# Graph attention on one core: blocks of x moved to GpSimd's queue, statistics and deviations moved against the projection

## The chip, the cores and the metric

The kernel runs on one core of a Trainium2 chip. The metric is the device time of one execution in microseconds (us). A core has five engines that run their own instruction streams and meet only at semaphores: PE (TensorE, matmuls; PEld is its weight load), DVE (VectorE), ACT (ScalarE), POOL (GpSimd) and SP (SyncE, here only a queue that issues transfers). Transfers between HBM and the on-chip memory are issued by SP, ACT or POOL and run on 16 DMA engines that all of them share.

## The reference

One layer of a graph attention network over N = 8192 nodes with 256 features, in float32:

```python
h = jnp.maximum(_layernorm(x, axis=-1), 0.0)          # per node, eps 1e-5
hp = h @ W1 + b1                                      # 8192 x 256, projected rows
e = leaky_relu((hp @ a1)[:, None] + (hp @ a2)[None, :] + b2, 0.2)
attention = softmax(where(adj > 0, e, -1e12), axis=1)  # 8192 x 8192
out = x + elu(attention @ hp)
```

`adj` is int32, 8192 x 8192 (268 MB), symmetric, with ones on the diagonal and about 4 others in a row: nearly all of its entries are zero. `x` is 8.4 MB.

## The kernel before

The kernel reads the whole of `adj` once, finds in it the columns that any row of a group of 8 rows has set, and then gathers only those projected rows from a table in HBM. Work goes in 64 steps (one per tile of 128 rows), and each step has 4 **transfers** of `adj`, 1 MB each (`CHUNKS = 4`), so there are 256 transfers, counted by n.

For each transfer SP issues the load into a ring of 5 buffers (L423, `ADJ_RING`); ACT turns it into signs in bf16 (`take_signs`, L475, a ring of 4); PE packs 8 rows into one number with 4 matmuls (`add_signs`, L587). After every second step DVE takes the largest numbers (`take_top`, L765), lists them and turns them into indices; POOL gathers the rows (L458, 512 gathers of 128 rows), and DVE, ACT and PE make the softmax weights and the weighted sums (L828 to L867), and ACT stores the tiles. The gathers begin some steps behind the reading and then run beside it to the end.

Beside the first 8 steps (`HEAD = 8`, 32 transfers) runs the **projection**, which the change touches. x comes in 16 **blocks** of 512 nodes (`BLOCK * BATCH` = 4 tiles, 512 KB, `load_x`, L402), the projected rows are made in 32 batches of 256 nodes, one beside each transfer:

- DVE `take_stats(m)` (L676, L680): mean and variance of block m; needs the block to have landed.
- ACT `deviations(m)` (L488): square root of the variances of block m.
- DVE `norm(n)` (L688, L694): reciprocal (once a block) and the normed batch n.
- PE `turn(n)` (L554): transposes batch n. ACT `rectify(n)` (L483): ReLU out of PSUM.
- PE `project(n)` (L565): the product with W1 and with two further columns W1 a1 and W1 a2, which DVE puts into `w_ext` at the start (L910 to L914).
- DVE `take_rows(n)` (L704, L708): adds the bias, out of PSUM. POOL stores them to the table in HBM (L446).

All orders are written out by hand, and each engine runs its list strictly in order. In the head, transfer n means for PE `add_signs(n)`, `project(n)`, `turn(n + 2)`; for ACT `take_signs(n)`, `rectify(n + 1)` and, at odd n, `deviations((n + 5) / 2)`; for DVE `norm(n + 3)`, `take_rows(n)` and, at even n, `take_stats(n / 2 + 3)`. Every 8 transfers DVE has two `take_top` between `norm` and `take_rows`, and a short listing (L772, L775) behind it. `project(n)` waits until `take_rows(n - 1)` has read PSUM; `take_signs(n)` waits for its transfer and for a free buffer of signs; SP's load n waits for `take_signs(n - 5)`. SP loads x block n / 2 + 3 ahead of transfer n. Four semaphores `x_in` serve the blocks in turn.

Of the kernel before, what the change touches and what calls it, by code (L numbers as in the profile page):

```python
# [6 lines left out]
ALU = mybir.AluOpType  # L7
# [24 lines left out]
S1 = D + 1  # L32
# [8 lines left out]
BATCH = 2  # L41
BATCHES = TILES // BATCH
BLOCK = 2
BLOCKS = BATCHES // BLOCK
H_RING = 8

# [76 lines left out]
def gat_kernel(nc, x, adj, W1, b1, a1, a2, b2, out):  # L123
# [13 lines left out]
    with ctx:  # L137
# [113 lines left out]
        logits_order = sem("logits_order")  # L251
        finish_order = sem("finish_order")
        x_in = [sem(f"x_in{i}") for i in range(4)]
        params_in = sem("params_in")
        ident_ready = sem("ident_ready")
        pool_consts = sem("pool_consts")
        scaled_ready = sem("scaled_ready")
# [59 lines left out]

        block = ctx.enter_context(nc.Block())

        def general_loads(sp):  # L320
# [77 lines left out]
        @block.sync  # L398
        def _(sp):

            def load_x(m):
                sp.dma_start(x_sb[:, m * BLOCK * BATCH:(m + 1) * BLOCK * BATCH, :], x_block[m]).then_inc(x_in[m % 4], 16)  # L402

            load_x(0)
            sp.dma_start(w_ext[:, 0:KD, 0:D], W1.rearrange("(k p) f -> p k f", p=P)).then_inc(params_in, 16)
            sp.dma_start(w_ext[:, KD, 0:D], b1.rearrange("(o f) -> o f", o=1).broadcast_to([P, D])).then_inc(params_in, 16)
            sp.dma_start(b2_col[:, :], b2.broadcast_to([P, 1])).then_inc(params_in, 16)
            sp.dma_start(a_rows[:, 0, :], a1.rearrange("(o f) -> o f", o=1).broadcast_to([P, D])).then_inc(params_in, 16)
            sp.dma_start(a_rows[:, 1, :], a2.rearrange("(o f) -> o f", o=1).broadcast_to([P, D])).then_inc(params_in, 16)
            for m in range(1, 3):  # L410
                load_x(m)
            for k, u in enumerate(unit_of_step):
                for c in range(CHUNKS):
                    n = k * CHUNKS + c
                    if n % 2 == 0 and n // 2 + 3 < BLOCKS:

                        if n // 2 >= 1:
                            sp.wait_ge(x_in[(n // 2 - 1) % 4], 16 * ((n // 2 - 1) // 4 + 1))
                        load_x(n // 2 + 3)
                    row_block, col, _ = u.chunk(k - u.first, c)  # L420
                    if n >= ADJ_RING:
                        sp.wait_ge(signs_done, n - ADJ_RING + 1)
                    sp.dma_start(adj_sb[:, n % ADJ_RING, :, :], adj_v[u.tile0 + row_block][col // (2 * PIECE)])\  # L423
                        .then_inc(adj_in[n % ADJ_RING], 16)

            sp.wait_ge(flag_ready, 1)
            needed = sp.value_load(flag[0:1, 0:1], min_val=0, max_val=1)
            with sp.If(needed != 0):
                general_loads(sp)
            sp.nop()  # L430

        @block.gpsimd
        def _(pool):
            pool.memset(ident[:, :], 0.0).then_inc(ident_ready, 1)
            pool.wait_ge(ident_ready, 1)
# [3 lines left out]
            pool.iota(column_low[:, :], pattern=[[0, PIECE // D], [1, D]], base=0, channel_multiplier=0)\  # L439
                .then_inc(pool_consts, 1)  # L440
            pool.memset(unwritten, 0.0)
            pool.memset(weights[:, :, :, :], 0.0).then_inc(pool_consts, 1)

            for m in range(BATCHES):
                pool.wait_ge(h_read, m + 1)
                pool.dma_start(table_batch[m], h_sb[m % H_RING][:, :, 0:ROW]).then_inc(table_stored[m % H_RING], 16)  # L446

# [21 lines left out]
        def _(act):  # L469
# [21 lines left out]
            def rectify_beside(n):  # L491

                if n + 1 < BATCHES:
                    rectify(n + 1)
                if n == 0:
                    deviations(2)
                elif n % 2 == 1 and (n + 5) // 2 < BLOCKS:
                    deviations((n + 5) // 2)

# [45 lines left out]
        def _(pe):  # L545
# [12 lines left out]
            def project(m):  # L558
                q = m % 2
                pe.wait_ge(acts_t_ready, m + 1)  # L560
                if m >= 1:
                    pe.wait_ge(h_read, m)
# [108 lines left out]
        def _(dve):  # L671

            def take_stats(m):
                dve.wait_ge(x_in[m % 4], 16 * (m // 4) + 16)
                for i in range(BLOCK * BATCH):
# [35 lines left out]
            def project_beside(n):  # L711
# [3 lines left out]
                if n % (2 * CHUNKS) == 2 * CHUNKS - 1:  # L715
                    for k in (n // CHUNKS - 1, n // CHUNKS):
                        take_top(k, unit_of_step[k])
                take_rows(n)
                if n % 2 == 0 and n // 2 + 3 < BLOCKS:
                    take_stats(n // 2 + 3)  # L720

            def end_projection(setup):
# [172 lines left out]
            norm(0)  # L895
            norm(1)
            dve.wait_ge(ident_ready, 2)
            setup.link(nc.vector.tensor_tensor(
# [10 lines left out]
            for c, a in ((S2, 1), (S1, 0)):  # L909
# [3 lines left out]
                setup.link(nc.vector.reduce_sum(w_ext[:, :, c], product, AX))  # L913
            setup.link(nc.vector.tensor_tensor(bias_ext[:, S1:S1 + 1], bias_ext[:, S1:S1 + 1], b2_col[:, :], ALU.add))  # L914

            take_stats(1)
            take_stats(2)
# [84 lines left out]
```

## Time and profile before

| what | value |
|---|---|
| runs before | 935.04, 924.73 and 934.2 us; median 934.2 |
| the profiled execution | 931.1 us, of which the span of the core is 929.3 |
| mean granted TensorE clock | 0.876 |
| busy share of the span | PE 72%, ACT 64%, POOL 59%, DVE 55% |
| moved by DMA | 337.11 MB, mean 363 GB/s; q1 (SP's) 277.50 MB, q0 (POOL's) 50.57 MB |
| rate in 40 slices of 23.2 us | slices 1 to 7: 304 310 378 345 353 364 343; then mostly 380 to 410; the last three 111 68 47 |
| transfers of adj, to landing | 12.5 us median (256) |

The profile is of one execution. Rows of the chain of waits name what held the end up; rows of the timeline give start, length, engine, line, operation, and in brackets how long the engine had stood idle and what released it. The windows give busy time by engine for a stretch, with the granted clock, the DMA engines' busy share and the rate.

### The profile page before, as it was taken

What the parts mean: (1) busy time and instruction counts of PE and PEld (TensorE: products, weight loads), DVE (VectorE), ACT (ScalarE), POOL (GpSimd) and SP (SyncE); (2) the same over time, 40 slices, a digit from 0 to 9 for tenths busy, and PEclk for the clock granted to TensorE, in tenths of its full rate; (3) what the DMA queues carried; (4) which work ended last, traced back from release to release, by engine and by line L of the source; (5) the groups of instructions that cost most, each with busy time, mean ns of one, the idle gap of its engine ahead of it and who ended that gap; (6) DMA issues with size and microseconds to landing.
All of it is one profiled execution on the core that took longest, in us unless ns stands there. A gap on an engine that the chain in (4) does not pass through costs nothing.

```text
span 929.3 us, 10284 instructions
## 1 busy us (share of the span) xinstructions
PE 671.5 (72%) x2654; PEld 398.0 (43%) x2654; DVE 510.0 (55%) x2272; ACT 593.9 (64%) x498; POOL 548.1 (59%) x557
## 2 busy tenths in 40 slices
PE   1688788557768858777876778768778687777674
PEld 0456556124434534343533544335344445344363
DVE  7666775722474446533564156465655375766652
ACT  0556558766667766866777677677668577566411
POOL 2111112277737773777557772777777777777762
PEclk9999999778797979887977898799989897889777
DMA  8899999999999999999999999999999999999321
GB/s 304 310 378 345 353 364 343 410 399 402 359 394 400 401 402 406 409 400 401 405 410 402 401 378 417 401 401 375 405 390 388 402 382 404 380 403 359 111 68 47
DMA packets 82570, 337.11 MB, mean 363 GB/s; under 512 B 16438, under 2 KB 37498, under 8 KB 49744
## 3 DMA queue, kind: packets, MB, share of 16 engines
q1 hardware_dynamic: 46160, 277.50, 76.4%
q0 software_dynamic: 27136, 50.57, 15.3%
q10 hardware_dynamic: 9216, 8.39, 2.6%
q8 instruction: 21, 0.34, 0.1%
q14 instruction: 37, 0.30, 0.1%
HBM read 344.85 MB, written 16.81 MB: 389 GB/s over the span
## 4 chain that ended last, share of the span: by engine, by line
PE 26%; POOL 20%; DVE 19%; issue 18%; DMA 9%; ACT 6%; POOLq 1%; ACTq 0%; DVEq 0%
POOL gathered L458 20%; PE ps L627 12%; PE ps L587 9%; DVE winners L765 6%; ACT signs L475 6%; DMA adj_sb<-adj 5%; DMA gathered<-table,index 4%; PE ps L565 3%; DVE stats L676 2%; DVE remaining L775 2%; DVE shortlists L772 1%; DVE gathered L704 1%; DVE slots L772 1%; DVE exp_out L864 1%; POOLq L458 1%
## 5 line engine op out<-in xcount | busy, mean ns | idle before, releaser
L458 POOL DMA_INDIRECT gathered<-table,index x512 | 516.8, 1009 | 222.6 <-issue 153.5
L475 ACT ACTIVATE signs<-adj_sb,below 128x2048 bf16<-128x2048 int32 x256 | 505.0, 1997 | 90.5 <-DMA adj_sb<-adj 86.7
L587 PE MATMUL ps<-signs,scaled 128*128 128x512 bf16 (+2 forms) x1024 | 285.7, 426 | 93.2 <-ACT signs L475 93.2
L627 PE MATMUL ps<-gathered,weights 128*128 128x258 f32 x1024 | 268.5, 422 | 12.5 <-DVE weights L847 12.4
L627 PEld LDWEIGHTS ps<-gathered,weights 128*128 128x128 f32 x1024 | 217.2, 215 | 69.0 <-DVE weights L847 17.9
L587 PEld LDWEIGHTS ps<-signs,scaled 128*128 128x128 bf16 (+2 forms) x1024 | 102.0, 109 | 245.1 <-ACT signs L475 121.1
L765 DVE MAX8 winners<-ps 128x8 f32<-128x128 f32 x512 | 104.4, 279 | 93.4 <-PE ps L587 93.3
L576 PE MATMUL ps<-column,column_lhs 128*128 128x512 bf16 x128 | 49.2, 476 | 102.3 <-DVE winners L765 98.0
L828 DVE TENSOR_TENSOR logits<-s_spread,gathered 128x64 f32<-128x64 f32 x64 | 14.1, 221 | 183.8 <-DMA gathered<-table,index 183.6
L446 POOL DMA_DIRECT2D table<-gathered x32 | 23.5, 735 | 119.1 <-DVE s_cols L708 119.1
L510 ACT ACTIVATE relu_out<-ps,recip 128x256 f32<-128x256 f32 x64 | 29.9, 468 | 94.4 <-DVE recip L857 94.3
L502 ACT ACTIVATE exps<-logits,zero_col 128x64 f32<-128x64 f32 x64 | 21.8, 341 | 71.7 <-DVE logits L832 71.6
L576 PEld LDWEIGHTS ps<-column,column_lhs 128*128 128x128 bf16 x128 | 7.9, 102 | 136.1 <-DVE winners L765 130.8
L565 PE MATMUL ps<-w_ext,gathered 128*128 128x258 f32 x256 | 63.4, 391 | 0.3 <-DVE s_cols L708 0.2
L565 PEld LDWEIGHTS ps<-w_ext,gathered 128*128 128x128 f32 x256 | 49.0, 197 | 13.8 <-issue 5.4
L704 DVE TENSOR_TENSOR gathered<-ps,w_ext 128x516 f32<-128x516 f32 x32 | 22.1, 690 | 41.9 <-PE ps L565 41.9
L511 ACT ACTIVATE exp_out<-ps,zero_col,recip 128x256 f32<-128x256 f32 x64 | 35.7, 558 | 0.0
L483 ACT ACTIVATE gathered<-ps 128x512 f32<-128x512 f32 x32 | 18.8, 587 | 26.4 <-PE ps L554 26.4
L864 DVE SCALAR_TENSOR_TENSOR exp_out<-exp_out,x_sb 128x256 f32<-128x256 f32 x64 | 26.6, 415 | 13.9 <-DMA out<-result 12.2
L847 DVE SCALAR_TENSOR_TENSOR weights<-row_bit,exps 64x64 f32<-64x64 int32 x128 | 27.6, 215 | 11.5 <-ACT exps L502 9.1
L488 ACT ACTIVATE std<-mean_var,eps_col 128x4 f32<-128x4 f32 x16 | 4.8, 297 | 45.2 <-DVE mean_var L680 45.2
L772 DVE MAX8 shortlists<-remaining 128x8 f32<-128x128 f32 x96 | 28.3, 295 | 3.3
(96 smaller groups left out, 396.5 us busy)
## 6 DMA issues: line engine op xcount, KB each, us to landing
adj_sb<-adj SPq DMA_DIRECT2D x256, 1024.0 KB, 12.5
table<-gathered POOLq DMA_DIRECT2D x32, 257.0 KB, 8.1
x_sb<-x SPq DMA_DIRECT2D x16, 512.0 KB, 10.0
gathered<-table,index POOLq DMA_INDIRECT x512, 6.1
out<-result ACTq DMA_DIRECT2D x64, 128.0 KB
w_ext<-L_gnn_W SPq DMA_DIRECT2D x1, 256.0 KB, 3.8
bound<-L_gnn_a SPq DMA_DIRECT2D x2, 128.0 KB, 6.5
w_ext<-L_gnn_b SPq DMA_DIRECT2D x1, 128.0 KB, 3.9
```

Of the source, the lines that this page charges most:

```text
L458: pool.indirect_dma_start(out=gathered[:, t % RING, q, 0:ROW], out_offset=None, in_=table, in_offset=bass.IndirectOffsetOnAxis(ap=index[:, ...
L475: nc.scalar.activation(signs[:, n % SIGN_RING, :, :], adj_sb[:, n % ADJ_RING, :, :], ACT.Sign, bias=below[:, :]).then_inc(signs_done, 1)
L510: nc.scalar.activation(relu_out[:, q, :], out_ps[q][:, 0:D], ACT.Relu, scale=recip[:, q:q + 1])
L511: nc.scalar.activation(exp_out[:, q, :], out_ps[q][:, 0:D], ACT.Exp, bias=zero_col[:, :], scale=recip[:, q:q + 1]).then_inc(acts_done, 1)
L565: last = nc.tensor.matmul(h_ps[:, i, :], acts_t[:, q, k, i * P:(i + 1) * P], w_ext[:, k, :], start=(k == 0), stop=(k == KD - 1))
L576: nc.tensor.matmul(sums[k % 2][:, cols], column_lhs[:, kind, :], column[:, cols], start=True, stop=False)
L587: last = nc.tensor.matmul(sums[h][rows, cols], scaled[:, at, 0:u.groups], signs[:, n % SIGN_RING, h, cols], start=False, stop=(at == u.n - 1))
L627: last = nc.tensor.matmul(out_ps[q], weights[:, q, i, :], gathered[:, t % RING, i, :], start=(i == 0), stop=(i == PAIRS - 1))
L704: nc.vector.tensor_tensor(h_sb[ring], h_ps, bias_ext.rearrange("p (o f) -> p o f", o=1).broadcast_to([P, BATCH, WIDE]), ALU.add).then_inc( ...
L765: last = nc.vector.max(winners[:, k - u.first, s * 8:(s + 1) * 8], by_seg[:, s, :])
L772: picked = nc.vector.max(top[:, 8 * r:8 * r + 8], taken)
L864: nc.vector.scalar_tensor_tensor(exp_out[:, q, :], exp_out[:, q, :], 1.0, x_sb[:, t, :], ALU.min, ALU.add)\
```

## The change

The x blocks 3 to 15 are issued by POOL instead of SP: blocks 3 and 4 between POOL's start-up work, block m / 2 + 5 ahead of the table store of each even batch m. Blocks 0 to 2 get semaphores of their own. On DVE `take_stats` stands ahead of `take_rows` at even transfers. On ACT the `deviations` of a block come one transfer later: block n / 2 + 2 at even n, where it was block (n + 5) / 2 at odd n (block 2 stays at transfer 0). At the start `take_stats(1)` moves ahead of the identity and parameter work, and PE's first projection waits for a new semaphore, `params_ready`, which until then followed from the order on DVE and ACT.

```diff
--- before.py
+++ after.py
@@ -42,6 +42,7 @@
 BATCHES = TILES // BATCH
 BLOCK = 2
 BLOCKS = BATCHES // BLOCK
+X_FIRST = 3
 H_RING = 8
 
 
@@ -250,9 +251,11 @@
         s1_order = sem("s1_order")
         logits_order = sem("logits_order")
         finish_order = sem("finish_order")
+        x_first_in = [sem(f"x_first_in{i}") for i in range(X_FIRST)]
         x_in = [sem(f"x_in{i}") for i in range(4)]
         params_in = sem("params_in")
         ident_ready = sem("ident_ready")
+        params_ready = sem("params_ready")
         pool_consts = sem("pool_consts")
         scaled_ready = sem("scaled_ready")
         column_ready = sem("column_ready")
@@ -317,6 +320,11 @@
 
         block = ctx.enter_context(nc.Block())
 
+        def x_landed(m):
+            if m < X_FIRST:
+                return x_first_in[m], 16
+            return x_in[(m - X_FIRST) % 4], 16 * ((m - X_FIRST) // 4 + 1)
+
         def general_loads(sp):
             sp.wait_ge(g_s2, 1)
             sp.dma_start(s2_dram, s_rows[:, :]).then_inc(g_s2_stored, 16)
@@ -399,7 +407,8 @@
         def _(sp):
 
             def load_x(m):
-                sp.dma_start(x_sb[:, m * BLOCK * BATCH:(m + 1) * BLOCK * BATCH, :], x_block[m]).then_inc(x_in[m % 4], 16)
+                sp.dma_start(x_sb[:, m * BLOCK * BATCH:(m + 1) * BLOCK * BATCH, :], x_block[m])\
+                    .then_inc(x_landed(m)[0], 16)
 
             load_x(0)
             sp.dma_start(w_ext[:, 0:KD, 0:D], W1.rearrange("(k p) f -> p k f", p=P)).then_inc(params_in, 16)
@@ -407,16 +416,11 @@
             sp.dma_start(b2_col[:, :], b2.broadcast_to([P, 1])).then_inc(params_in, 16)
             sp.dma_start(a_rows[:, 0, :], a1.rearrange("(o f) -> o f", o=1).broadcast_to([P, D])).then_inc(params_in, 16)
             sp.dma_start(a_rows[:, 1, :], a2.rearrange("(o f) -> o f", o=1).broadcast_to([P, D])).then_inc(params_in, 16)
-            for m in range(1, 3):
+            for m in range(1, X_FIRST):
                 load_x(m)
             for k, u in enumerate(unit_of_step):
                 for c in range(CHUNKS):
                     n = k * CHUNKS + c
-                    if n % 2 == 0 and n // 2 + 3 < BLOCKS:
-
-                        if n // 2 >= 1:
-                            sp.wait_ge(x_in[(n // 2 - 1) % 4], 16 * ((n // 2 - 1) // 4 + 1))
-                        load_x(n // 2 + 3)
                     row_block, col, _ = u.chunk(k - u.first, c)
                     if n >= ADJ_RING:
                         sp.wait_ge(signs_done, n - ADJ_RING + 1)
@@ -431,6 +435,14 @@
 
         @block.gpsimd
         def _(pool):
+            def load_x(m):
+
+
+                if m >= X_FIRST + 4:
+                    pool.wait_ge(*x_landed(m - 4))
+                pool.dma_start(x_sb[:, m * BLOCK * BATCH:(m + 1) * BLOCK * BATCH, :], x_block[m])\
+                    .then_inc(x_landed(m)[0], 16)
+
             pool.memset(ident[:, :], 0.0).then_inc(ident_ready, 1)
             pool.wait_ge(ident_ready, 1)
             pool.affine_select(out=ident[:, :], in_=ident[:, :], compare_op=ALU.not_equal, fill=1.0, base=0,
@@ -438,10 +450,14 @@
             pool.iota(column_high[:, :], pattern=[[D, PIECE // D], [0, D]], base=0, channel_multiplier=0)
             pool.iota(column_low[:, :], pattern=[[0, PIECE // D], [1, D]], base=0, channel_multiplier=0)\
                 .then_inc(pool_consts, 1)
+            load_x(X_FIRST)
+            load_x(X_FIRST + 1)
             pool.memset(unwritten, 0.0)
             pool.memset(weights[:, :, :, :], 0.0).then_inc(pool_consts, 1)
 
             for m in range(BATCHES):
+                if m % 2 == 0 and m // 2 + X_FIRST + 2 < BLOCKS:
+                    load_x(m // 2 + X_FIRST + 2)
                 pool.wait_ge(h_read, m + 1)
                 pool.dma_start(table_batch[m], h_sb[m % H_RING][:, :, 0:ROW]).then_inc(table_stored[m % H_RING], 16)
 
@@ -492,10 +508,8 @@
 
                 if n + 1 < BATCHES:
                     rectify(n + 1)
-                if n == 0:
-                    deviations(2)
-                elif n % 2 == 1 and (n + 5) // 2 < BLOCKS:
-                    deviations((n + 5) // 2)
+                if n % 2 == 0 and (n + 4) // 2 < BLOCKS:
+                    deviations((n + 4) // 2)
 
             def exponents(t):
                 act.wait_ge(logits_ready, t + 1)
@@ -558,6 +572,8 @@
             def project(m):
                 q = m % 2
                 pe.wait_ge(acts_t_ready, m + 1)
+                if m == 0:
+                    pe.wait_ge(params_ready, 1)
                 if m >= 1:
                     pe.wait_ge(h_read, m)
                 for i in range(BATCH):
@@ -671,7 +687,7 @@
         def _(dve):
 
             def take_stats(m):
-                dve.wait_ge(x_in[m % 4], 16 * (m // 4) + 16)
+                dve.wait_ge(*x_landed(m))
                 for i in range(BLOCK * BATCH):
                     last = nc.vector.bn_stats(stats[:, m % 2, i, :], x_sb[:, m * BLOCK * BATCH + i, :])
                 last.then_inc(stats_order, 1)
@@ -715,9 +731,9 @@
                 if n % (2 * CHUNKS) == 2 * CHUNKS - 1:
                     for k in (n // CHUNKS - 1, n // CHUNKS):
                         take_top(k, unit_of_step[k])
-                take_rows(n)
                 if n % 2 == 0 and n // 2 + 3 < BLOCKS:
                     take_stats(n // 2 + 3)
+                take_rows(n)
 
             def end_projection(setup):
                 dve.wait_ge(h_read, BATCHES)
@@ -894,6 +910,7 @@
             take_stats(0)
             norm(0)
             norm(1)
+            take_stats(1)
             dve.wait_ge(ident_ready, 2)
             setup.link(nc.vector.tensor_tensor(
                 spread, ident[:, :].rearrange("p (g b) -> p g b", b=BITS),
@@ -911,9 +928,10 @@
                     product, w_ext[:, :, 0:D],
                     a_rows[:, a, :].rearrange("p (o f) -> p o f", o=1).broadcast_to([P, KD + 1, D]), ALU.mult))
                 setup.link(nc.vector.reduce_sum(w_ext[:, :, c], product, AX))
-            setup.link(nc.vector.tensor_tensor(bias_ext[:, S1:S1 + 1], bias_ext[:, S1:S1 + 1], b2_col[:, :], ALU.add))
-
-            take_stats(1)
+            nc.vector.tensor_tensor(bias_ext[:, S1:S1 + 1], bias_ext[:, S1:S1 + 1], b2_col[:, :], ALU.add)\
+                .then_inc(params_ready, 1)
+            dve.wait_ge(params_ready, 1)
+
             take_stats(2)
             norm(2)
             dve.wait_ge(pool_consts, 2)
```

DVE, transfers 2 and 3 (before). The L704 and L708 rows are `take_rows`, L694 `norm`, L676 and L680 `take_stats`.

```order
L694 TENSOR_SCALAR gathered<-x_sb,mean_var,rstd 128x256 [waits turned_ready]
L704 TENSOR_TENSOR gathered<-ps,w_ext 128x516 [waits h_ready]
L708 COPY s_cols<-gathered 128x4 [waits rows_order]
L676 BN_STATS stats<-x_sb 128x6 [waits x_in0]
L680 BN_AGGR mean_var<-stats 128x2 [waits stats_order]
L688 RECIPROCAL rstd<-std 128x4 [waits std_ready]
L694 TENSOR_SCALAR gathered<-x_sb,mean_var,rstd 128x256 [waits turned_ready,rstd_order]
```

The same place after the change: L720 and L724 are `take_rows`, L710 `norm`, L692 and L696 `take_stats`.

```order
L710 TENSOR_SCALAR gathered<-x_sb,mean_var,rstd 128x256 [waits turned_ready]
L692 BN_STATS stats<-x_sb 128x6 [waits x_in1]
L696 BN_AGGR mean_var<-stats 128x2 [waits stats_order]
L720 TENSOR_TENSOR gathered<-ps,w_ext 128x516 [waits h_ready]
L724 COPY s_cols<-gathered 128x4 [waits rows_order]
L704 RECIPROCAL rstd<-std 128x4 [waits std_ready]
L710 TENSOR_SCALAR gathered<-x_sb,mean_var,rstd 128x256 [waits turned_ready,rstd_order]
```

The statistics now stand ahead of the row that waits for the projection (`h_ready`), and the reciprocal behind it no longer follows statistics directly.

ACT at the start of the head (before), where L475 is `take_signs`, L483 `rectify`, L488 `deviations`:

```order
L475 ACTIVATE signs<-adj_sb,below 128x2048 [waits adj_in1]
L483 ACTIVATE gathered<-ps 128x512 [waits h_ready,turned_ready]
L488 ACTIVATE std<-mean_var,eps_col 128x4 [waits var_ready]
L475 ACTIVATE signs<-adj_sb,below 128x2048 [waits adj_in2]
L483 ACTIVATE gathered<-ps 128x512 [waits h_ready,turned_ready]
L475 ACTIVATE signs<-adj_sb,below 128x2048 [waits adj_in3]
```

The same place now (L491 `take_signs`, L499 `rectify`, L504 `deviations`):

```order
L491 ACTIVATE signs<-adj_sb,below 128x2048 [waits adj_in1]
L499 ACTIVATE gathered<-ps 128x512 [waits h_ready,turned_ready]
L491 ACTIVATE signs<-adj_sb,below 128x2048 [waits adj_in2]
L499 ACTIVATE gathered<-ps 128x512 [waits h_ready,turned_ready]
L504 ACTIVATE std<-mean_var,eps_col 128x4 [waits var_ready]
L491 ACTIVATE signs<-adj_sb,below 128x2048 [waits adj_in3]
```

The deviations of block 3 moved from behind transfer 1 to behind transfer 2.

POOL after the change, from its start-up work on (L443 is the new `load_x`, L462 the table store, which stood alone, 32 in a row, before):

```order
L451 IOTA column_low 128x1024
L443 DMA x_sb<-x 128x4x256 x2
L455 MEMSET gathered 128x2080
L456 MEMSET weights 128x2048
L443 DMA x_sb<-x 128x4x256
L462 DMA table<-gathered 128x2x257 [waits h_read] x2
L443 DMA x_sb<-x 128x4x256
L462 DMA table<-gathered 128x2x257 [waits h_read] x2
L443 DMA x_sb<-x 128x4x256 [waits x_in0]
```

Each block's load stands behind the store of the batch before it and so behind that batch's `take_rows`.

## Rows read from the trace of the kernel before

**Rows 1.** Windows: stretch, length, busy by engine, granted clock, DMA share, GB/s.

```profile
24.00:50.00 26.00, 18.35 (x84) 13.02 (x84) 15.53 (x59) 16.11 (x17) 3.21 (x4) 1.00 0.88 316
50.00:140.00 90.00, 71.73 (x346) 50.37 (x344) 66.01 (x260) 52.67 (x53) 15.23 (x21) 0.96 1.01 360
140.00:144.00 4.00, 2.79 (x14) 2.14 (x15) 1.17 (x4) 3.52 (x3) 0.72 (x1) 1.00 0.60 115
144.00:164.00 20.00, 18.96 (x93) 12.24 (x91) 12.20 (x45) 16.78 (x12) 4.35 (x6) 1.00 1.01 392
164.00:184.00 20.00, 9.54 (x30) 3.14 (x31) 14.62 (x62) 14.85 (x8) 5.27 (x6) 0.80 1.01 411
164.00:860.00 696.00, 514.14 (x1958) 288.31 (x1959) 362.80 (x1670) 487.00 (x388) 479.78 (x476) 0.86 1.01 396
```

**Rows 2.** Waits from 0 to 210 us: engine line <- releaser, us, times, longest.

```profile
ACT std L488 <- DVE mean_var L680: 45.2, 15, 16.3
ACT signs L475 <- DMA adj_sb<-adj: 8.2, 10, 1.8
```

**Rows 3.** Chain of waits, one pair of transfers: start us, us, what.

```profile
76.06 0.70 DVE gathered L704
...
76.96 1.32 DVE stats L676 x4
...
78.92 2.00 ACT signs L475
...
83.78 0.70 DVE gathered L704
```

**Rows 4.** Timeline of the same pair; in brackets the idle time before and its releaser.

```profile
76.06 0.69 DVE L704 TENSOR_TENSOR gathered<-ps,w_ext 128x516 f32<-128x516 f32 x1 [2.82 <-PE ps L565]
...
78.71 0.30 ACT L488 ACTIVATE std<-mean_var,eps_col 128x4 f32<-128x4 f32 x1 [1.62 <-DVE mean_var L680]
```

**Rows 5.** Chain of waits late in the head, where no block is left.

```profile
147.49 0.86 PE ps L587 x4
...
150.56 0.86 PE ps L587 x4
```

**Rows 6.** Timeline of DVE: `take_rows` of transfers 7, 8 and 15.

```profile
63.27 0.67 DVE L704 TENSOR_TENSOR gathered<-ps,w_ext 128x516 f32<-128x516 f32 x1
...
68.34 0.70 DVE L704 TENSOR_TENSOR gathered<-ps,w_ext 128x516 f32<-128x516 f32 x1 [1.21 <-PE ps L565]
...
98.04 0.67 DVE L704 TENSOR_TENSOR gathered<-ps,w_ext 128x516 f32<-128x516 f32 x1
```

**Rows 7.** Timeline of the start, 0 to 40 us.

```profile
13.93 0.29 DVE L898 TENSOR_TENSOR bound<-ident,powers 128x128 f32<-128x128 f32 x1 [2.60 <-POOL ident L436]
...
14.84 1.03 POOL L439 IOTA column_low<- 128x1024 int16 x1
...
20.16 1.87 PE L576 MATMUL ps<-column,column_lhs 128*128 128x512 bf16 x4 [4.24 <-DVE column L906]
...
24.01 0.16 DVE L914 TENSOR_TENSOR w_ext<-w_ext,b_col 128x1 f32<-128x1 f32 x1
...
30.47 3.07 PE L565 MATMUL ps<-w_ext,gathered 128*128 128x258 f32 x8
...
36.95 0.69 DVE L704 TENSOR_TENSOR gathered<-ps,w_ext 128x516 f32<-128x516 f32 x1
```

**Rows 8.** DMA issues from 60 to 130 us: KB each, median us to landing.

```profile
adj_sb<-adj SPq DMA_DIRECT2D x16, 1024.0 KB, 10.8
table<-gathered POOLq DMA_DIRECT2D x16, 257.0 KB, 8.4
x_sb<-x SPq DMA_DIRECT2D x6, 512.0 KB, 10.9
```

**Rows 9.** One line's instructions (L402), the 16 loads of x.

```profile
DMA to landing us min/median/max: 3.6/10.0/15.8
```

**Rows 10.** The page's groups of instructions: count, busy us, mean ns, idle before, releaser.

```profile
L446 POOL DMA_DIRECT2D table<-gathered x32 | 23.5, 735 | 119.1 <-DVE s_cols L708 119.1
```

## The prediction

> **What bounds the kernel now.** I read the windows first, because the share of busy time is a mean over stages. From 164 us to 860 us the DMA engines move 396 GB/s at a busy share of 1.01, and just before, with nothing but adj in flight for the most part, 411 [rows 1]. That long stage is at the rate of the transfers. The head is not: 316 GB/s from 24 to 50 us, 360 from 50 to 140, 115 for four microseconds at 140, and only when the blocks of x have all been used, from 144 us, 392 [rows 1]. Its busy share of 1.01 at 360 GB/s looks like a full queue, but the reader is to see two things against that: ACT waited for a transfer of adj for only 8.2 us up to 210 us [rows 2], and a transfer lands 10.8 us after its issue [rows 8], while the ring of five buffers gives it nearly five transfers of time, some 20 us at the pace below. So the loads are early, and something else sets the head's pace.
>
> The waits name it: ACT stood 45.2 us, 15 times, in front of the square root of the variances, waiting for DVE [rows 2]; 16.3 us of it at the start, so 28.9 us in the other 14, about 2 us each. The chain of waits shows the loop, which repeats with little change: `take_rows` on DVE, the statistics behind it, ACT's signs, PE's packing and projection, and again `take_rows`, 7.72 us for two transfers (76.06 to 83.78) [rows 3]. The timeline of that pair shows ACT idle for 1.62 us until the variances come, with the signs of the next transfer queued behind it [rows 4]. It is a loop because the statistics, which need only x, stand behind a row that needs the projection, and the next signs stand behind those statistics. Where no block is left, the loop is gone: packing starts at 147.49 and again at 150.56, 3.07 us a transfer, 6.14 a pair [rows 5].
>
> **The change, part by part.**
>
> *The pairs.* The new order cuts that loop: statistics ahead of `take_rows`, and the deviations a transfer later, so that ACT finds the variances made. A pair with a block can then fall from 7.72 to 6.14 us, 1.6 us less. DVE has room: in the pair of rows 4 it stands idle 2.82 us in all, so its work is 7.72 - 2.82 = 4.9 us, below 6.14. The statistics take about 1.7 us (1.32 and the aggregation up to ACT's start at 78.71) [rows 3, 4] and lie in the idle time ahead of `take_rows`. That cover is thin: 1.2 us of idle time is left. Behind a `take_top`, DVE is late already (it idles 1.21 us ahead of the row at 68.34, not 2.82) [rows 6], and there statistics put ahead of `take_rows` hold the next projection up by up to 1.7 - 1.2 = 0.5 us; I take 0.6 lost for such a pair. A round of eight transfers, 34.77 us from 63.27 to 98.04 [rows 6], has three free pairs and one such pair: 3 x 1.6 - 0.6 = 4.2 us less, 30.6. The first round has three free pairs, 4.8 us; the second and third 4.2 each; the last has one block, behind a `take_top`: nothing. Sum 13.2 us.
>
> *The start.* `take_stats(1)` moves into DVE's idle 2.60 us ahead of 13.93 [rows 7], where its 1.7 us fit. ACT, which stood 16.3 us for it [rows 2], can take the first signs some ten microseconds earlier, when adj has landed. Then others are late: PE's column matmuls run until about 22 us (20.16 and 1.87), the parameters are ready at 24.17 (24.01 and 0.16) [rows 7], and behind PE's new wait for them stand the next turn, the packing and all later projections; DVE's `take_rows(0)` and POOL's first store wait on that. Before, that projection started at 30.47 and took 3.07 [rows 7]; now it may run from 24.2 to 27.3. DVE does statistics 2, two steps of norm with a reciprocal, and statistics 3 by 24.2 + 1.7 + 1.5 + 1.7 = 29.1 (a norm taken as 0.7, like the row of its size in rows 6), `take_rows(0)` by 30.0, PE the second projection by about 32, so that `take_rows(1)` starts near 32 instead of 36.95 [rows 7]: 4.9 us. It needs block 3, which POOL issues after 15.87 (14.84 and 1.03) [rows 7], by about 27.4, some 10.5 us later. Loads of x landed after 10.0 us in the median and 15.8 at most [rows 9]; at 15.8 the gain here is gone. Ends 0 and 4.9; I take 4.5, by the median.
>
> *The queue.* SP is relieved of 13 issues; it only ever waits for ACT's buffers, so that is worth nothing. POOL gets 13 issues. POOL's own table store costs 0.735 us [rows 10], and a block has twice the bytes; between 0.7 and 1.5 us each, beside 119.1 us in which POOL waited ahead of those 32 stores [rows 10]: nothing on the path. A block is issued behind `take_rows` of the odd batch and is used five transfers later, about 19 us; the store on this queue lands after 8.4 us, x on SP's after 10.9 [rows 8]. The new `x_in` waits name a block issued eight transfers earlier, and cost nothing by the same rows. SP's loads of adj no longer have x ahead of them.
>
> *What is late next.* By waits alone the head would shorten by 4.5 + 13.2 = 17.7 us. But then the transfers come into play: a round moves 8 x 1.049 MB of adj, 4 x 0.524 of x and 8 x 0.263 of table, 12.6 MB, and in 30.6 us that is 412 GB/s, above what the rows show for such a mix. So I cost the head a second time, by bytes. What it left unmoved against 396 GB/s, the rate of the long stage, is (396 - 316) x 26 + (396 - 360) x 90 + (396 - 115) x 4 + (396 - 392) x 20 = 6.5 MB [rows 1], which at 396 GB/s is 16.5 us. With 392, the rate of adj and table together, it is 6.0 MB and 15.1 us; with 411, adj alone, 8.6 MB and 21.8. I take 396, since x, table and adj together are nearest to the long stage's mixture: 16.5 us, and it is the smaller of the two sums. The ring starts the head with loaded buffers, so the two may mix; 15 to 18 stays the core.
>
> What follows the head moves with it: the gathers hang on its last `take_rows` and its last table store, and from 164 us on the bytes set the pace at either end. So the whole gain should reach the end: 931.1 - 16.5 = 914.6 for the profiled execution, which lies 3.1 us below the median of the runs shown, 934.2 (they go from 924.7 to 935.0). From the median it is 917.7. I forecast the middle, **916 us**.
>
> *A rule against this.* The row shows 396 GB/s over 696 us [rows 1]. The Trainium skill's page "DMA: Bandwidth & Descriptors", in the section on bandwidth, says that loads from HBM are held at about 358 GB/s by the core's share of HBM. By that the head would be full at 360 and the gain only some 6 us, an estimate by that page. The trace disagrees here.
>
> **The rivals.**
>
> *More.* The mix can go at up to 411, and the sum by waits holds or is exceeded: 17.7 to 21.8 us, 912 to 916 from the median. For it: adj alone showed 411, and the pairs' loop is read directly. Against: no row has x, table and adj together above 396. Chance 0.28.
>
> *The head's mix is full already.* The table stores and 1 KB rows of x could keep the engines at 360, as the share of 1.01 says [rows 1]. Then only 24 to 50 and 140 to 144 us can fill up: 44 x 26 + 245 x 4 = 2.1 MB, 5.4 us, so 926 to 929. The Trainium skill's figure above ("DMA: Bandwidth & Descriptors", on bandwidth) would make it this case. Against: 392 with six stores on POOL in 20 us [rows 1], and 8.2 us of waiting for adj. Chance 0.15.
>
> *The wait only moves.* Statistics ahead of `take_rows` delay it by their whole 1.7 us in each pair, PE waits for DVE where ACT did, and the pairs gain nothing; the start's 4.5 us stay: about 929. For it: DVE has 1.2 us of spare time only. Against: it is idle 2.82 us just there. Chance 0.08.
>
> *Slower: x comes late.* DVE now waits for a block ahead of `take_rows`, so that a late block holds PE, ACT and POOL, whose next x load stands behind that same `take_rows`. The five transfers of lead then take at least the landing time. At 4.35 us a transfer (34.77 / 8) nothing is won in the rounds if a block lands after 21.7 us; at 27 us a transfer takes 5.4, 1.05 us more on 22 transfers, 23 us less the start's 4.5: 953. It decides from 22 us on. Against: 15.8 is the longest seen, on the busier queue. For: no block was ever loaded from this queue. Chance 0.06.
>
> **How the numbers follow.** The forecast, with 14 to 18.6 us of gain, has the remaining 0.43. The line of 2% (about what can be told from no change here) lies at 18.7 us below 934.2, or 915.5, very near: of the forecast's chance I count 0.14 on the far side, as the runs alone spread by 10 us, and all of *more*. That gives 0.42 faster by over 2%, 0.06 slower, and 0.52 within. The range of 8 in 10 goes from 905 (21.8 us off the profiled execution is 909.3, less 4 of the 6.4 us by which the lowest run lies under it) to 929, where the full mix and the moved wait end; the late x and half of the extremes stay out.
>
> **What would show it.** Right: in the head no wait of ACT for the variances beyond the first block, pairs near 6.2 to 7 us, rounds near 31 to 32 us, 390 GB/s or more from 30 to 140 us, ACT waiting for adj before 150 us, and the first gather some 16 us earlier than now. Wrong: rows of PE waiting for `take_rows` in each pair (the moved wait), of DVE's statistics waiting for x (late x), or the head full at 360 GB/s with ACT waiting for adj from the beginning; or a shorter head whose gain is lost again between 160 and 860 us.

## The result and the profile after

The changed kernel takes 914.86 us (median of six runs, 913.32 to 915.74), the kernel before 930.97 (six runs, 924.73 to 935.04): a ratio of 0.9841, 95% interval 0.9818 to 0.9865, some 15 us by the ratio. The forecast was 916, in a range of 905 to 929. The profiled executions are 915.23 and 931.1 us, their spans 913.4 and 929.3.

Windows of the changed kernel, the stretches after 124 us set 16 us earlier than in [rows 1], with the same columns:

```profile
24.00:50.00 26.00, 23.14 (x115) 16.75 (x117) 21.39 (x81) 19.13 (x19) 7.25 (x10) 1.00 1.01 379
50.00:124.00 74.00, 59.30 (x293) 41.75 (x298) 58.28 (x230) 47.35 (x46) 17.47 (x25) 1.00 1.01 392
124.00:128.00 4.00, 4.00 (x22) 3.09 (x22) 1.97 (x6) 1.78 (x3) 1.34 (x2) 1.00 1.02 390
128.00:148.00 20.00, 18.81 (x91) 12.52 (x91) 11.45 (x42) 16.08 (x12) 4.29 (x6) 1.00 1.00 390
148.00:844.00 696.00, 516.51 (x1929) 289.23 (x1961) 364.08 (x1670) 489.50 (x389) 477.69 (x473) 0.85 1.01 397
```

The head now runs at 379 to 392 GB/s, where it had 316, 360 and 115 [rows 1]; the long stage is as it was, 397 where it had 396. The four microseconds at 115 GB/s are gone. The waits up to 194 us:

```profile
ACT std L504 <- DVE mean_var L696: 19.5, 3, 8.3
ACT signs L491 <- DMA adj_sb<-adj: 13.1, 15, 1.7
PE ps L581 <- DVE s_cols L724: 12.0, 8, 1.9
DVE stats L692 <- DMA x_sb<-x: 6.3, 6, 1.7
```

ACT's wait for the variances was 45.2 us in 15 pieces [rows 2]; 3 pieces are left, all before 27 us. The one of 16.3 us has become two, of 3.9 and 8.3, and ACT's first signs begin at 15.62 us, where they began at 26.74. The waits for transfers are longer (19.4 us together, where 8.2 were), and PE now waits eight times for `take_rows`. The waits for x behind the start, one by one:

```profile
69.41 1.41 DVE L692 BATCH_NORM_STATS2 stats<-x_sb 128x6 f32<-128x256 f32 x4 [0.20 <-DMA x_sb<-x]
...
77.38 1.41 DVE L692 BATCH_NORM_STATS2 stats<-x_sb 128x6 f32<-128x256 f32 x4 [1.67 <-DMA x_sb<-x]
...
95.03 1.40 DVE L692 BATCH_NORM_STATS2 stats<-x_sb 128x6 f32<-128x256 f32 x4 [1.04 <-DMA x_sb<-x]
...
102.82 1.41 DVE L692 BATCH_NORM_STATS2 stats<-x_sb 128x6 f32<-128x256 f32 x4 [1.49 <-DMA x_sb<-x]
...
110.70 1.41 DVE L692 BATCH_NORM_STATS2 stats<-x_sb 128x6 f32<-128x256 f32 x4 [1.57 <-DMA x_sb<-x]
```

These five are for blocks of GpSimd's queue (the sixth, 0.39 us at 11.73, is for block 1, which SP loads). ACT stood in front of no transfer of adj between 16 and 142 us. So in this profile the only transfers that the head waits for, from its start to 142 us, are late blocks of x. Of PE's eight waits four follow such a late block, three stand behind a `take_top`, and one is at the start. Timelines of DVE and ACT in one pair, against [rows 4]:

```profile
40.17 1.40 DVE L692 BATCH_NORM_STATS2 stats<-x_sb 128x6 f32<-128x256 f32 x4
...
41.90 0.66 DVE L720 TENSOR_TENSOR gathered<-ps,w_ext 128x516 f32<-128x516 f32 x1
...
44.93 0.70 DVE L720 TENSOR_TENSOR gathered<-ps,w_ext 128x516 f32<-128x516 f32 x1 [1.32 <-PE ps L581]
```

```profile
39.64 0.29 ACT L504 ACTIVATE std<-mean_var,eps_col 128x4 f32<-128x4 f32 x1
...
45.86 0.29 ACT L504 ACTIVATE std<-mean_var,eps_col 128x4 f32<-128x4 f32 x1
```

The square root no longer has a bracket: ACT finds the variances made. The pair takes 45.86 - 39.64 = 6.22 us, was 7.72 [rows 3]. DVE goes from the statistics straight into `take_rows`, with no idle time between: in this pair the cover was just wide enough.

The copy that ends `take_rows`, for transfers 1, 5, 7 and 31, and the last gather, in the kernel before:

```profile
37.67 0.17 DVE L708 COPY s_cols<-gathered 128x4 f32<-128x4 f32 x1
...
53.10 0.17 DVE L708 COPY s_cols<-gathered 128x4 f32<-128x4 f32 x1
...
63.98 0.17 DVE L708 COPY s_cols<-gathered 128x4 f32<-128x4 f32 x1
...
161.17 0.17 DVE L708 COPY s_cols<-gathered 128x4 f32<-128x4 f32 x1
...
910.49 0.99 POOL L458 DMA_INDIRECT gathered<-table,index  x1 [0.30 <-issue]
```

The same for transfers 1, 5, 7, 15, 23 and 31, and the last gather, after the change:

```profile
33.23 0.17 DVE L724 COPY s_cols<-gathered 128x4 f32<-128x4 f32 x1
...
45.66 0.17 DVE L724 COPY s_cols<-gathered 128x4 f32<-128x4 f32 x1
...
53.63 0.17 DVE L724 COPY s_cols<-gathered 128x4 f32<-128x4 f32 x1
...
84.64 0.17 DVE L724 COPY s_cols<-gathered 128x4 f32<-128x4 f32 x1
...
117.95 0.17 DVE L724 COPY s_cols<-gathered 128x4 f32<-128x4 f32 x1
...
145.99 0.17 DVE L724 COPY s_cols<-gathered 128x4 f32<-128x4 f32 x1
```

```profile
895.03 1.00 POOL L474 DMA_INDIRECT gathered<-table,index  x1 [0.30 <-issue]
```

The copy of transfer 31 comes 15.2 us earlier than before, the last gather 15.5, and the span is 15.9 us shorter. What the head gained reached the end whole. But the three rounds of eight transfers between 53.63 and 145.99 are uneven, 31.0, 33.3 and 28.0 us, and of that the experiments had to tell the cause.

### The profile page after: what moved, and what is told of

The parts are those of the page before. It is cut to its first block, busy times and chain, and to the rows that moved or that the text cites. A ratio compares the mean times of both kernels' runs of the same rounds, so it can differ in the third digit from the quotient of the medians.

```text
span 913.4 us, 10244 instructions
## 1 busy us (share of the span) xinstructions
PE 669.5 (73%) x2613; PEld 396.4 (43%) x2654; DVE 512.2 (56%) x2272; ACT 595.3 (65%) x498; POOL 557.4 (61%) x570
## 4 chain that ended last, share of the span: by engine, by line
PE 26%; POOL 20%; DVE 20%; issue 17%; DMA 12%; ACT 2%; POOLq 1%; SPq 0%; ACTq 0%; DVEq 0%
POOL gathered L474 20%; PE ps L643 13%; PE ps L603 9%; DVE winners L781 6%; DMA gathered<-table,index 6%; DMA x_sb<-x 4%; PE ps L581 3%; DMA adj_sb<-adj 3%; DVE remaining L791 2%; ACT signs L491 2%; DVE stats L692 1%; DVE shortlists L788 1%; DVE slots L788 1%; DVE gathered L720 1%; DVE exp_out L880 1%
## 5 line engine op out<-in xcount | busy, mean ns | idle before, releaser
L491 ACT ACTIVATE signs<-adj_sb,below 128x2048 bf16<-128x2048 int32 x256 | 505.5, 1998 | 94.6 <-DMA adj_sb<-adj 94.2
L603 PE MATMUL ps<-signs,scaled 128*128 128x512 bf16 (+2 forms) x996 | 282.7, 428 | 81.0 <-ACT signs L491 78.9
L643 PEld LDWEIGHTS ps<-gathered,weights 128*128 128x128 f32 x1024 | 218.5, 216 | 72.0 <-DVE weights L863 19.4
L592 PE MATMUL ps<-column,column_lhs 128*128 128x512 bf16 x115 | 46.5, 488 | 93.2 <-DVE winners L781 86.5
L462 POOL DMA_DIRECT2D table<-gathered x32 | 22.8, 714 | 96.7 <-DVE s_cols L724 96.7
L516 ACT ACTIVATE exps<-logits,zero_col 128x64 f32<-128x64 f32 x64 | 21.8, 341 | 64.8 <-DVE logits L848 64.8
L581 PEld LDWEIGHTS ps<-w_ext,gathered 128*128 128x128 f32 x256 | 46.2, 189 | 29.0 <-issue 21.2
L499 ACT ACTIVATE gathered<-ps 128x512 f32<-128x512 f32 x32 | 19.0, 595 | 35.5 <-PE ps L568 35.5
L720 DVE TENSOR_TENSOR gathered<-ps,w_ext 128x516 f32<-128x516 f32 x32 | 21.7, 679 | 21.8 <-PE ps L581 21.8
L568 PE MATMUL ps<-ident,gathered 128*128 128x128 f32 x128 | 20.0, 282 | 12.7 <-POOL ident L448 12.1
```

Of the source, the lines that this page charges most:

```text
L491: nc.scalar.activation(signs[:, n % SIGN_RING, :, :], adj_sb[:, n % ADJ_RING, :, :], ACT.Sign, bias=below[:, :]).then_inc(signs_done, 1)
L581: last = nc.tensor.matmul(h_ps[:, i, :], acts_t[:, q, k, i * P:(i + 1) * P], w_ext[:, k, :], start=(k == 0), stop=(k == KD - 1))
L592: nc.tensor.matmul(sums[k % 2][:, cols], column_lhs[:, kind, :], column[:, cols], start=True, stop=False)
L603: last = nc.tensor.matmul(sums[h][rows, cols], scaled[:, at, 0:u.groups], signs[:, n % SIGN_RING, h, cols], start=False, stop=(at == u.n - 1))
L643: last = nc.tensor.matmul(out_ps[q], weights[:, q, i, :], gathered[:, t % RING, i, :], start=(i == 0), stop=(i == PAIRS - 1))
L720: nc.vector.tensor_tensor(h_sb[ring], h_ps, bias_ext.rearrange("p (o f) -> p o f", o=1).broadcast_to([P, BATCH, WIDE]), ALU.add).then_inc( ...
```

## The experiments

Three theories. **1, orders and bytes:** the new orders cut the loop, and then the bytes of the head set its pace. **2, queue:** x out of SP's queue is what pays. **3, late x:** the changed head is held by x that lands late from GpSimd's queue. Each time is a median, and each ratio is to the kernel before, which ran beside it on the same chip: 929.8 us beside the first four edits; 928.29 beside the old start, the two with fewer bytes, and the parameter loads on ACT; 931.27 beside the others.

**The orders without the queue.** Edit: POOL's `load_x` calls taken out, SP's put back:

```diff
+                    if n % 2 == 0 and n // 2 + X_FIRST < BLOCKS:
+                        if n // 2 >= 4:
+                            sp.wait_ge(*x_landed(n // 2 + X_FIRST - 4))
+                        load_x(n // 2 + X_FIRST)
```

> The change without its queue: blocks 3 to 15 of x are loaded by SP ahead of the adj transfers as before; all the new orders stay. Theory 1 (the orders cut the loop, the transfers' bytes then set the head's pace): the bytes are the same and SP's issues are not on the path, so 913 to 918 us, ACT's waits for the variances at 20 us or less up to 194 us, and 385 GB/s or more from 50 to 124 us. Theory 2 (moving x out of SP's queue is what pays, since adj no longer stands behind x): most of the gain is gone, 925 to 931 us. Theory 3 (after the change the pace is set by x landing late from GpSimd's queue): on SP's queue x is earlier, DVE no longer waits for it and the time falls below 913 us.

914.04 us, ratio 0.984 (0.9816 to 0.9863): all of the gain. The waits up to 194 us moved to the other transfer:

```profile
ACT signs L491 <- DMA adj_sb<-adj: 23.0, 17, 3.4
ACT std L504 <- DVE mean_var L696: 17.1, 3, 7.4
DVE stats L692 <- DMA x_sb<-x: 1.1, 1, 1.1
```

DVE hardly waits for x here, ACT waits for adj instead, and the copy of transfer 31 stands at 145.56, 0.4 us from the changed kernel's. Which transfer is late changed with the queue; where the head ends hardly did, in one profile each. Theory 2 falls, and theory 3 in its simple form.

**The queue without the orders.** Edit: statistics, deviations and start as before, x on POOL as changed.

> The queue alone: blocks 3 to 15 of x loaded by GpSimd's queue, with the orders on DVE and ACT as before the change. Theory 1: the loop of take_rows, statistics, deviations and signs is whole, so the time stays with that of before, 927 to 934 us, with ACT waiting some 40 us for the variances and 7.7 us for a pair. Theory 2: most of the gain is here, 915 to 920 us.

930.77 us, ratio 1.001 (0.9996 to 1.0024). Nothing, as theory 1 has it:

```profile
ACT std L504 <- DVE mean_var L698: 46.0, 15, 16.6
```

**One order at a time.** Edits: in the first, `deviations((n + 5) // 2)` at odd n again; in the second, `take_rows(n)` ahead of `take_stats` again.

> The changed kernel with the deviations back at the odd transfers: statistics ahead of take_rows, queue and start as changed. If statistics ahead of the wait cut the loop by themselves (they are done before the projection of their transfer ends, and ACT asks for them a transfer and a half later), 913 to 917 us and no ACT wait for the variances after the start. If the later deviations are needed too, ACT still waits about 1 us in each pair and the time is 920 to 928 us.

> The changed kernel with the statistics back behind take_rows: deviations a transfer later, queue and start as changed. If the later deviations cut the loop by themselves (ACT asks after the next signs, some 3 us later than the statistics are done), 913 to 918 us. If the statistics must stand ahead, ACT or DVE waits again in each pair, and the time is 920 to 928 us.

914.28 us (0.9827, 0.9802 to 0.9852) and 913.84 us (0.9825, 0.98 to 0.985). Either alone cuts the loop: with the statistics ahead the variances are mostly made before ACT asks, with the deviations later ACT's next signs run while DVE makes them. Neither cut is as clean as both. In the first ACT waited 27.6 us in 9 pieces, six of them, of 0.5 to 1.4 us, behind the start, where none was expected; in the second a pair takes 6.43 us instead of 6.22. That costs nothing in the end: the copies of transfer 31 stand at 146.04 and 145.24, beside the changed kernel's 145.99. Equal times do not show that the two moves are worth the same, since transfers are waited for in all three.

**The old start.** Edit: `take_stats(1)` behind the parameter work again.

> The changed kernel with the statistics of block 1 back behind the parameter work; queue and the orders in the pairs as changed. The prediction's working gives the start 4.5 us by waits. Theory 1a (that gain reaches the end): 917 to 920 us, some 4 to 5 more than the changed kernel. Theory 1b (the head is paced by bytes and ring buffers loaded meanwhile give the start back): 914 to 916 us.

916.93 us (0.9874, 0.9847 to 0.9902), between the two. By the ratios, whose intervals overlap, the start is worth some 3 us. In its profile the copy of transfer 31 stands at 151.26, 5.3 us later than in the changed kernel, and the last gather at 897.32, only 2.3 later. What made up the rest behind the head is not shown; the profiles of one and the same kernel differ there by more (below). Between the queue alone (1.001) and this edit (0.9874) lie the orders in the pairs: some 13 us, by the ratios on two chips.

**Fewer bytes, after and before.** Edit, in both kernels: the tiles of the odd blocks from 5 on are read from the block before, and not loaded. It leaves those six blocks of x out.

```diff
+        def held(m):
+            return m - 1 if m >= 5 and m % 2 == 1 else m
```

> The changed kernel without the loads of blocks 5, 7, 9, 11, 13 and 15 of x: the block before each is used in its place, so that the engines do the same work and 6 x 0.524 = 3.1 MB are not moved, all of it in the head. Theory 1 (after the change bytes set the head's pace, at about 396 GB/s): 7.9 us less, 906 to 909 us. If waits set the pace: 913 to 916 us. Theory 3 (late x sets it): also less, as three blocks in six are no longer waited for, but by DVE's waits for x, 6.3 us up to 194 us, at most.

> The same six blocks of x not loaded, in the kernel before the change. Theory 1 (before the change the loop of waits set the head's pace and the transfers had time to spare): no gain, 928 to 932 us. If the head was at the transfers' limit already, at 360 GB/s: 3.1 MB less are 8.7 us, 921 to 923 us.

In the kernel before: 929.78 us (1.0004, 0.9985 to 1.0023). 3.1 MB fewer are worth nothing there; the old head was not at the transfers' limit, for all its busy share of 1.01. In the changed kernel: 909.36 us (0.9793, 0.9764 to 0.9823), below the changed kernel's 0.9841, with intervals that just overlap, and not by all of 7.9 us. By its time alone this run does not part theory 1 from theory 3, for with the six blocks the waits for x go too: 0.9 us is left of them, at the start. Its copies of transfers 1, 7, 15, 23 and 31:

```profile
33.58 0.17 DVE L730 COPY s_cols<-gathered 128x4 f32<-128x4 f32 x1
...
53.99 0.17 DVE L730 COPY s_cols<-gathered 128x4 f32<-128x4 f32 x1
...
82.96 0.17 DVE L730 COPY s_cols<-gathered 128x4 f32<-128x4 f32 x1
...
111.93 0.17 DVE L730 COPY s_cols<-gathered 128x4 f32<-128x4 f32 x1
...
139.97 0.17 DVE L730 COPY s_cols<-gathered 128x4 f32<-128x4 f32 x1
```

Rounds of 29.0, 29.0 and 28.0 us: no wait for x or adj stands between 17 and 138 us here, so that is the pace of packing and projection without transfers. The changed kernel's 31.0 and 33.3 lie above it by 2.0 and 4.3 us, and its five waits for x make up 1.87 and 4.10 of that.

**Again, side by side.** Run on one chip: the changed kernel itself, the one with fewer x, and one with each x block issued four transfers earlier.

```diff
-            load_x(X_FIRST)
-            load_x(X_FIRST + 1)
+            for m in range(X_FIRST, X_FIRST + 4):
+                load_x(m)
```

> The changed kernel once more, beside the next three on one chip, so that differences of a few microseconds can be told. Every theory: 0.984 of the kernel before, 913 to 917 us.

> The changed kernel without the loads of six blocks of x (the block before each is used in its place), beside the changed kernel on one chip. If bytes are the whole of the head's pace, 7.9 us less than it; if the head is paced by bytes in part and by the loop of packing and projection (29.0 us a round, as this kernel's rounds were) in the rest, 5 to 7 us less.

> The changed kernel with each x block issued by GpSimd four transfers earlier (blocks 3 to 6 at the start, then block m/2 + 7). Theory 1 (bytes): DVE no longer waits for x, ACT waits for adj instead, and the time stays within 2 us of the changed kernel. Theory 3 (x is late because it is issued late): the 6.3 us of DVE's waits come back, 908 to 911 us.

920.37 us (0.9865, 0.983 to 0.99), 915.22 us (0.9824, 0.9799 to 0.9849) and 914.21 us (0.9832, 0.9803 to 0.9862). The changed kernel spreads more on this chip (from 914.54 to 924.22, where it had 913.32 to 915.74), the kernel before does not (928.33 to 934.33), and the three intervals overlap: the differences of 5 to 6 us have the expected sign for fewer x and are not shown by times. Most of the spread is behind the head: in the profiled execution of 924.22 us the copy of transfer 31 is 2.4 us later than in the earlier one, and the last gather comes 738.5 us after the first, where it came 732.0 after it. The even pace of the fewer x did not come again either. Its rounds were 29.0, 31.9 and 28.5 us, ACT waiting for adj in the second; the copy of transfer 31 stood at 143.57, 4.9 us ahead of the changed kernel's 148.42 beside it. The profile of the earlier x is clearer than its time:

```profile
ACT signs L491 <- DMA adj_sb<-adj: 26.4, 26, 2.5
DVE stats L692 <- DMA x_sb<-x: 0.8, 1, 0.8
```

The waits for x behind the start are gone, those for adj have doubled from 13.1 us, and the copy of transfer 31 stands at 142.87, 3.1 us ahead of the first changed profile and 5.6 ahead of the second. So part of DVE's waits for x (6.3 and 7.0 us in those two) came back in the head, with no byte fewer, and part went over to adj. The time lies 6.2 us below the changed kernel's beside it, which is theory 3's difference and not the 2 us of theory 1; but the intervals overlap, and against the first six runs the ratio is all but the same (0.9841). Whether the gain reaches the end stays open.

**Two tries at the start.** Edits: the five parameter loads issued by ACT; and DVE's parameter work ahead of the identity, with GpSimd's two large memsets moved to batch 26.

> The changed kernel with the five parameter loads issued by ACT, idle until 9.4 us, instead of SP, so that SP issues x and adj 2.7 us earlier. If bytes set the pace from the start (the transfers run at 19 to 172 GB/s between 4.5 and 8.25 us in the changed kernel): 2 to 3 us less, 911 to 913 us. If what the head gains there is lost in waits, 914 to 916 us.

> The changed kernel with DVE's parameter work ahead of the identity, casts and column work, and GpSimd's two large memsets moved from the start to batch 26, where it is idle. The first take_rows should start near 26 us instead of 29.5. If waits at the start reach the end: 3 to 4 us less than the changed kernel. If the bytes that the head must move take the start back, as with the old start (5.3 us later at the last take_rows, 2.4 us at the last gather): 1 to 2 us less.

915.95 us (0.9857, 0.9828 to 0.9885) and 920.46 us (0.9885, 0.9858 to 0.9912; beside the changed kernel's 0.9865): neither is shown to be better. In the first GpSimd's identity came at 16.57 us, where the two profiles of the changed kernel have 11.73 and 13.69, and the copy of transfer 1 at 37.39, where they have 33.23 and 34.48. In the second the first copy came at 27.43, where they have 30.16 and 31.41, but the one of transfer 31 at 146.62, where they have 145.99 and 148.42: what the start won was lost on the way. Two places are seen: DVE waited 7.7 us for x, and beside the memsets, which now stand in the head, one copy of `take_rows` took 1.74 us instead of 0.17. No version here is shown to beat the changed kernel.

## Why the prediction was right, point by point

- **What bounds the head: right.** It took the head for held by ACT's wait for the variances, with transfers to spare. The kernel before with 3.1 MB fewer and the queue alone, worth nothing each, show it from one side, the two single orders from the other.
- **The pairs: the mechanism right, one term too small.** A pair without a `take_top` went from 7.72 to 6.22 us (6.14 forecast). The mis-sized term is the pair that ends in a `take_top`: from the copy of transfer 5 to that of 7 it went from 10.88 to 7.97 us, 2.9 less, where it was counted as a free pair of 1.6. So an undisturbed round is 29.0 us, not 30.6, and from the copy of transfer 1 to that of 31 the change without waits for transfers (fewer x) is 123.5 - 106.4 = 17.1 us, against 13.2 forecast; in the changed kernel, which does wait, 10.7. The pair behind a `take_top`, for which 0.6 us were taken as lost, lost 1.4 by its orders: 7.16 us with the queue alone, 8.56 after the change. Only 0.1 and 0.4 of that showed in two rounds, because the kernel before took 8.45 and 8.19 there. TensorE's granted clock had dropped to 0.50, its lower level of 1.2 GHz, after PE had been busy 1.39 of the 4 us from 60 to 64 in the first of the two; in the changed head it stayed at 1.00. The stretch of the drop in the kernel before:

```profile
64.00:66.00 2.00, 2.00 (x6) 0.95 (x5) 1.83 (x10) 0.00 (x0) 0.72 (x1) 0.50 0.94 379
```

- **The start: right.** 4.5 us were taken; the copy of transfer 1 moved from 37.67 to 33.23, 4.4 us, and in the second profile of the changed kernel to 34.48, 3.2. Block 3 was there: no wait of DVE for it.
- **The queue: right in its worth, wrong in its landing.** Moving x is worth nothing, by both experiments on it. But the landing was taken from [rows 8] at 8.4 to 10.9 us, so that five transfers of lead were to be ample; of the seven blocks from 9 on five came late, 5.97 us together. The prediction did not reckon that a fuller head lengthens each transfer. From 60 to 130 us x landed on this queue after 10.4 us with the queue alone, and after 17.0 in the changed kernel, where adj took 15.7 instead of 10.8:

```profile
x_sb<-x POOLq DMA_DIRECT2D x7, 512.0 KB, 10.4
```

```profile
x_sb<-x POOLq DMA_DIRECT2D x6, 512.0 KB, 17.0
```

- **What is late next: right in its amount, only in part in its place.** The sum by bytes, 16.5 us at the long stage's 396 GB/s, was the smaller one and stands against 15.9 in the profiles; the head reached 379 to 392. The sum by waits, with the measured start and pairs, would have been 4.4 + 17.1 = 21.5, and 15.2 came at the last copy; of the 6.3 us between, 5.97 are the waits for x. Since the smaller sum was taken, the error in the pairs did not reach the forecast.

  The prediction looked for ACT waiting for adj; that began at 142 us only, and until then it was DVE that waited for x, which the prediction had named as a sign of *late x*. With x on SP's queue ACT did wait for adj, and the head ended within 0.4 us of the same time. That bytes set the pace is shown in part: of 7.9 us that 3.1 MB would be worth, 6.0 came at the end of the head in one pair of profiles and 4.9 in the other, and x issued earlier ended the head sooner with the same bytes.

  Two readings of the rates were off. The 411 GB/s belong to the first 20 us of the long stage [rows 1] and not to the time before it. The 15.1 and 21.8 us are the bytes missing against 392 and 411, divided by 396; at their own rates they are 15.2 and 21.0.

  The figure of about 358 GB/s (the Trainium skill, "DMA: Bandwidth & Descriptors", Bandwidth) was taken as the limit of this core. The same section of the Trainium skill says that each core gets about that much when both cores of an HBM domain stream. As a limit of a core that runs alone it is contradicted here by 392 in the head and 397 behind it.
- **The gain carried through: right.** 15.2 us at the last copy of the head, 15.5 at the last gather, in one profile each.
- **The rivals.** *Full already* and *the wait only moves* did not come; of the second there is a trace, PE's three waits of 1.9 us for `take_rows`, each behind a `take_top`. *More* is where the sum by waits would have led without waits for transfers. *Late x* had its mechanism, in five waits of 1.7 us at most; x landed after 18.9 us at the latest, and it decides from 22 on.

## What to carry to other kernels

Ask of each wait on the chain whether the waiting work needs what it stands behind, or only stands there: the statistics needed x alone, and either of two moves in the order, one row up on DVE or one transfer down on ACT, freed the loop. Then cost the gain a second time by the bytes of the stretch and take the smaller sum; a lead that was ample in a waiting stretch has to be checked again for the full one. Whether a head is at its transfers' limit is told by removing bytes, not by the busy share of the DMA engines.

## What the runs showed of the hardware

A busy share of 1.01 stood at 360 GB/s and at 411 [rows 1], and in the head of the 360 it was worth nothing to move 3.1 MB fewer. The share alone does not tell that the transfers are at their limit.

DVE's eight small casts at the start took 5.39 us in the changed kernel, where GpSimd issued two blocks of x and then set two large tiles to zero beside them, and 0.71 with the memsets moved away and GpSimd at rest. In the kernel before they took 1.38, and it was the two casts behind them that stood beside the memsets: 2.08 and 2.01 us, where in the changed one, with the memsets over, they took 0.42 and 0.52. The Trainium skill's page "GPSIMD Engine Reference", specifications, says that GpSimd shares its SBUF interfaces with VectorE, with contention for VectorE's instructions in a 2-port perf mode or with two SBUF inputs. The trace agrees in that the casts were held up beside GpSimd's work; which mode they ran in no run here shows.

```profile
14.08 5.39 DVE L920 CAST scaled<-column_of 128x16 bf16<-128x16 f32 x8
...
15.73 1.85 POOL L455 MEMSET gathered<- 128x2080 f32 x1
```

GpSimd's first mask instruction began between 10.73 and 16.57 us in the kernels here, though its input was ready by 0.94; what it waits for the profile does not show.
